# Norms around layer 0's cross attention: the factor per token moved behind the projections

**Trace summary.** The page is one execution under the profiler, slowest core; times in us unless marked ns, Lnnn a source line. Parts: engine busy times, 40 slices in busy tenths (PEclk is TensorE's granted clock), DMA queues, the critical chain, the costliest instruction groups (busy, mean ns, idle before and its releaser), DMA issues.

```text
span 2034.9 us, 35472 instructions
## 1 busy us (share of the span) xinstructions
PE 1918.8 (94%) x12620; PEld 1642.6 (81%) x12620; DVE 1113.8 (55%) x2663; ACT 830.2 (41%) x2198; POOL 887.1 (44%) x1037
## 2 busy tenths in 40 slices
PE   4999979997999999999999999998979999999998
PEld 3876767775999989888899879985458888887997
DVE  6777875666442553547676554222384766655422
ACT  2017526875211211256666423222235666652321
POOL 3340322341798999641121348840044212104884
PEclk9999988999999999999999999998989999999999
DMA  3110100010233333310000213322221000001332
GB/s 127 42 57 2 40 15 16 30 50 17 83 109 109 115 114 124 88 35 18 11 24 13 67 63 104 114 73 88 70 80 34 19 10 24 13 1 42 104 113 79
DMA packets 38190, 118.88 MB, mean 58 GB/s; under 512 B 6168, under 2 KB 10264, under 8 KB 38016
## 3 DMA queue, kind: packets, MB, share of 16 engines
q1 hardware_dynamic: 31408, 107.92, 17.3%
q10 hardware_dynamic: 6608, 8.68, 1.4%
HBM read 114.75 MB, written 1.84 MB: 57 GB/s over the span
## 4 chain that ended last, share of the span: by engine, by line
PE 82%; DVE 7%; POOL 5%; ACT 2%; issue 2%; DMA 1%; DVEq 0%; ACTq 0%; SPq 0%; POOLq 0%
PE psum L565 15%; PE psum L566 14%; PE psum L567 14%; PE psum L787 7%; PE psum L798 6%; PE psum L845 5%; PE psum L558 4%; PE psum L685 4%; PE psum L687 4%; PE psum L686 4%; POOL wl L1701 3%; DVE xc L1277 1%; DVE rstd L1262 1%; ACT probs_t L1042 1%; DVE total L1248 1%
## 5 line engine op out<-in xcount | busy, mean ns | idle before, releaser
L1701 POOL TENSOR_TENSOR wl<-raw,wh 128x256 fp32r<-128x256 f32 x656 | 518.9, 822 | 13.7
L565 PE MATMUL psum<-nh,wh 128*128 128x448 f32 x904 | 348.3, 385 | 15.3 <-DVEq L1477 8.0
L1693 POOL TENSOR_SCALAR wh<-raw 128x1024 fp32r<-128x1024 f32 x164 | 185.1, 1129 | 396.8 <-PE psum L567 158.4
L566 PE MATMUL psum<-nl,wh 128*128 128x448 f32 x904 | 336.9, 373 | 0.0
L567 PE MATMUL psum<-nh,wl 128*128 128x448 f32 x904 | 336.3, 372 | 0.0
L1042 ACT ACTIVATE probs_t<-masked_t,nmin 112x375 f32<-112x375 f32 (+1 forms) x384 | 202.6, 529 | 109.2 <-DVE nmin L1380 109.2
L1549 DVE TENSOR_TENSOR hid_l<-scr,hid_h 128x448 fp32r<-128x448 f32 x108 | 93.2, 863 | 229.0 <-ACT hid_h L1129 228.4
L565 PEld LDWEIGHTS psum<-nh,wh 128*128 128x128 f32 x904 | 174.7, 193 | 37.6 <-issue 12.5
L1380 DVE CUSTOM_DVE_ANT_0 masked_t<-psum,maskf 112x375 f32<-112x375 f32 x256 | 129.7, 544 | 116.9 <-PE psum L787 116.2
L798 PE MATMUL psum<-cst,probs_t 112*125 112x112 f32 (+1 forms) x1304 | 188.4, 274 | 3.8 <-ACT probsT_t L1069 3.4
L1069 ACT COPY probsT_t<-psum 125x336 f32<-125x336 f32 (+1 forms) x424 | 175.5, 456 | 40.4 <-PE psum L845 23.4
(11 more groups left out here) (182 smaller groups left out, 3861.9 us busy)
## 6 DMA issues: line engine op xcount, KB each, us to landing
raw<-in_walls SPq DMA_DIRECT2D x183, 512.0 KB, 3.5
raw<-in_ctxF SPq DMA_DIRECT2D x24, 375.0 KB, 3.0
ctxb<-in_ctxF ACTq DMA_DIRECT2D x8, 375.0 KB, 3.6
ctxt<-in_ctxK ACTq DMA_DIRECT2D x8, 375.0 KB
x<-in_xT ACTq DMA_DIRECT2D x2, 896.0 KB, 11.2
outT<-x SPq DMA_DIRECT2D x2, 896.0 KB, 5.1
mask<-in_kmask ACTq DMA_DIRECT2D x16, 41.0 KB, 2.6
vself<-in_tt SPq DMA_DIRECT2D x1, 448.0 KB, 6.5
```

The costliest lines, as they stand in the source:

```text
L565: nc.tensor.matmul(out, ah, bh, start=(i == 0), stop=False)
L566: nc.tensor.matmul(out, ah, bl, start=False, stop=False)
L1693: nc.gpsimd.tensor_scalar(high, src, 1.0, 1.0, ALU.mult, ALU.mult).then_inc(split_h, 1)
L1701: last = nc.gpsimd.tensor_tensor(low[cut], src[cut], high[cut].bitcast(F32), ALU.subtract)
```

**Timings so far.**

- time, median of 3 runs: 2036.79 us (2032.74 to 2040.6)
- time of the profiled execution: 2036.72 us
- its span: 2034.9 us
- mean granted TensorE clock in it: 0.977 of full speed
- PE busy: 1918.8 us (94%)
- DVE busy: 1113.8 us (55%)
- ACT busy: 830.2 us (41%)
- POOL busy: 887.1 us (44%)
- PE's share of the chain that ended last: 82%
- DVE's share of that chain: 7%
- POOL's share of that chain: 5%

**Computes.**

```python
def rms_norm(x, w):
    var = jnp.mean(x * x, axis=-1, keepdims=True)
    return w * (x * jax.lax.rsqrt(var + 1e-6))
...
hidden_states = residual + jnp.where(vm, ctx @ v_dense, ctx @ l_dense)
ci = rms_norm(hidden_states, ln_post_cross_w)              # norm 1
cq = heads(ci @ cq_w, 16, 16)
ckv = encoder_outputs @ ckv_w
...
cctx = sdpa(cq, ck, cv, causal=False)
hidden_states = hidden_states + cctx @ cdense_w
mi = rms_norm(hidden_states, ln_post_attn_w)               # norm 2
v_out = jax.nn.silu(mi @ v_gate) * (mi @ v_up) @ v_down
l_out = jax.nn.silu(mi @ l_gate) * (mi @ l_up) @ l_down
hidden_states = hidden_states + jnp.where(vm, v_out, l_out)
```

**Modification.** For norms 1 and 2 the projections get w * x, split into high and low without the factor per token. A new part "x" does this as soon as a half of x is whole: ScalarE makes `nh` as a scaled copy and squares x, VectorE makes `nl` and sums the squares. The factor 1/sqrt(mean + eps), which is the same for all features of a token, is applied to what comes out of the projection: in "cq" VectorE multiplies the PSUM tile by it into `xc`, ScalarE copies the high part and VectorE subtracts; in "mlp" VectorE multiplies the gate tile by it ahead of Silu (ScalarE read the PSUM tile itself before), and the mask that multiplied Silu's result is replaced by mask times factor (`vr2`, part "g"), which carries the factor of the up tile. Part "f" of these norms is then only the reciprocal. The hooks move: norm 1 of half 1 has its "x" behind the last tile of "dense" (its "s" was behind the first tile of "cq"), and norm 2 of half 1 spreads "x" over steps 3 to 6 of the first half of "mlp".

```diff
--- before.py
+++ after.py
@@ -150,6 +150,9 @@
          ("ln", "L3_xattn_ln_q_g", "L3_xattn_ln_q_b", 1e-5), ("ln", "L3_xattn_ln_ff_g", "L3_xattn_ln_ff_b", 1e-5)]
 
 S_PART = {"s": range(KD), "s0": range(2), "s1": range(2, KD)}
+
+LATE = (1, 2)
+X_PART = {"x": range(KD), "x0": range(1), "x1": range(1, 2), "x2": range(2, 3), "x3": range(3, KD)}
 
 
 class PoolPlan:
@@ -260,6 +263,8 @@
         kk = sb("kk", [P, 2, 2, 376], F32R)
         v1 = sb("v1", [P, 2, CH, 2 * P])
         ctxt = at("ctxt", [P, 4, CH * CC], F32, o_k)
+        rt = at("rt", [P, T], F32, o_k)
+        vr2 = at("vr2", [P, 2, HALF], F32, o_k + 4 * T)
         place[0] = max(place[0], o_k + 4 * 4 * CH * CC)
         o_c = place[0]
         ctxh = sb("ctxh", [P, 2, KC, 376], F32R)
@@ -371,6 +376,8 @@
         sq_used = sem("sq_used")
         summed_up = sem("summed_up")
         std_used = sem("std_used")
+        q_low = sem("q_low")
+        gated = sem("gated")
         normed = sem("normed")
         centred = sem("centred")
 
@@ -391,6 +398,7 @@
         ln_turn = {key: i for i, key in enumerate([o for o in order if NORMS[o[0]][0] == "ln"])}
 
         split_turn = {key: i for i, key in enumerate([o for o in order if o[0] != 5])}
+        raw_turn = {key: i for i, key in enumerate([o for o in order if o[0] != 5 and o[0] not in LATE])}
 
         def norm_done(eng, nn, half, k=KD - 1):
 
@@ -453,10 +461,10 @@
 
         SEQ = {
             "qk": [("norm", 0, 0, "s"), ("norm", 0, 0, "v"), ("table",), ("norm", 0, 0, "f")] + qk_order(parts(0, 1, s=(0, 0, 0), v=(0, 0, 1), f=(0, 0, 1))),
-            "dense": by_half(4, 1, parts(1, 0, s=(0, 3), v=(1, 0), f=(1, 1))),
-            "cq": by_half(2, 2, parts(1, 1, s=(0, 0), v=(0, 1), f=(0, 1))),
-            "cdense": by_half(4, 4, parts(2, 0, s=(1, 0), v=(1, 1), f=(1, 1))),
-            "mlp": by_half(ETILES, 1, both(spread(2, 1, 0), spread(3, 0, 1))),
+            "dense": by_half(4, 1, both(parts(1, 0, x=(0, 3), v=(1, 0), f=(1, 1)), parts(1, 1, x=(1, 3)))),
+            "cq": by_half(2, 2, parts(1, 1, v=(0, 0), f=(0, 1))),
+            "cdense": by_half(4, 4, parts(2, 0, x=(0, 3), v=(1, 0), f=(1, 1), g=(1, 1))),
+            "mlp": by_half(ETILES, 1, both(parts(2, 1, x0=(0, 3), x1=(0, 4), x2=(0, 5), x3=(0, 6), v=(0, 7), f=(0, 9), g=(0, ETILES - 1)), spread(3, 0, 1))),
             "Wq1": by_half(8, 2, parts(3, 1, a=(0, 0), m=(0, 1), s=(0, 2), v=(0, 3), f=(0, 4))),
             "Wo1": by_half(4, 1, parts(4, 0, a=(0, 3), m=(1, 0), s=(1, 0), v=(1, 1), f=(1, 2))),
             "ff1": by_half(16, 1, spread(4, 1, 0)),
@@ -472,8 +480,8 @@
         sums, sum_no = [], {}
         for name in SEQ:
             for it in SEQ[name]:
-                if it[0] == "norm" and it[3] in ("a", "s", "s0"):
-                    what = {"a": "m", "s": "v", "s0": "v"}[it[3]]
+                if it[0] == "norm" and it[3] in ("a", "s", "s0", "x", "x0"):
+                    what = "m" if it[3] == "a" else "v"
                     sums.append(({"m": "mean", "v": "var"}[what], it[1], it[2]))
                     sum_no[it[1], it[2], what] = len(sums)
         MLPS = ["mlp", "ff1", "ff3"]
@@ -504,6 +512,13 @@
                 eng.wait_ge(dense_done, half * KD + k + 1)
             else:
                 tile_done(eng, (X_OF_NORM[nn], half, k))
+
+        def x_whole(eng, nn, half):
+
+            if nn == 0:
+                x_ready(eng, nn, half, 0)
+            else:
+                x_ready(eng, nn, half, KD - 1)
 
         def norm_src(nn):
             return fused if nn == 5 else x
@@ -698,7 +713,7 @@
                     w = chunk("gu" if name == "mlp" else name, m, half)
                     src = [(nh_[:, k, hcols(half)], nl_[:, k, hcols(half)]) for k in range(KD)]
                     for e in range(2 if name == "mlp" else 1):
-                        n = begin_tile((name, half, m, e), ("act", "dve")[e])
+                        n = begin_tile((name, half, m, e), "dve" if name == "mlp" else "act")
                         blk = [slice((e * KD + k) * P, (e * KD + k + 1) * P) for k in range(KD)]
                         quads = [(w[0][:, blk[k]], w[1][:, blk[k]], *src[k]) for k in range(KD)]
                         if m == 0 and e == 0:
@@ -958,7 +973,17 @@
 
             def norm_part(nn, half, part):
                 kind, wname, bname, e = NORMS[nn]
-                if part in S_PART:
+                if part in X_PART:
+                    x_whole(act, nn, half)
+                    act.wait_ge(vec_in, 16)
+                    for k in X_PART[part]:
+                        i = turn_of[nn, half] * KD + k
+                        nc.scalar.activation(nh_[:, k, hcols(half)], x[:, k, hcols(half)], ACT.Copy,
+                                             scale=vec[:, VECS.index(wname), k:k + 1]).then_inc(nhigh, 1)
+                        if i >= 2:
+                            act.wait_ge(sq_used, i - 1)
+                        nc.scalar.activation(sq[:, i % 2, :], x[:, k, hcols(half)], ACT.Square).then_inc(sq_ready, 1)
+                elif part in S_PART:
                     for k in S_PART[part]:
                         i = turn_of[nn, half] * KD + k
                         if kind == "rms":
@@ -977,12 +1002,12 @@
                         act.wait_ge(std_used, turn_of[nn, half])
                     nc.scalar.activation(std[:, :], bank[:, 0:HALF], ACT.Sqrt,
                                          bias=eps[:, 0:1] if e == 1e-6 else eps[:, 1:2]).then_inc(emptied["act"], 1)
-                elif part[0] == "f" and nn != 5:
+                elif part[0] == "f" and nn != 5 and nn not in LATE:
 
                     for k in range(KD) if part == "f" else [int(part[1])]:
                         if k == KD:
                             continue
-                        act.wait_ge(nraw, split_turn[nn, half] * KD + k + 1)
+                        act.wait_ge(nraw, raw_turn[nn, half] * KD + k + 1)
                         if kind == "ln":
                             ins = nc.scalar.activation(nh_[:, k, hcols(half)], xc[:, k, :], ACT.Identity,
                                                        bias=vec[:, VECS.index(bname), k:k + 1])
@@ -1107,9 +1132,8 @@
 
             def cq(half, m):
 
-                n = plan.tiles["cq", half, m][0]
-                act.wait_ge(tile_ready, n + 1)
-                nc.scalar.mul(qch[:, m, hcols(half)], pool_bank(n)[:, 0:HALF], -0.25).then_inc(q_high, 1)
+                tile_done(act, ("cq", half, m))
+                nc.scalar.copy(qch[:, m, hcols(half)], xc[:, half * KC + m, :]).then_inc(q_high, 1)
 
             stage("cq", cq)
             attention(att_c0)
@@ -1132,14 +1156,13 @@
                     g = hid_no(name, half, m)
                     if name == "mlp" and m >= 1:
                         high(g - 1, scr[:, 2 + (g - 1) % 2, :])
-                    bank = empty((name, half, m, 0))
                     if name == "mlp":
-                        if g >= 2:
-                            act.wait_ge(hid_done, g - 1)
-                        nc.scalar.activation(scr[:, g % 2, :], bank[:, 0:HALF], ACT.Silu).then_inc(emptied["act"], 1)
+                        tile_done(act, (name, half, m, 0))
+                        nc.scalar.activation(scr[:, g % 2, :], scr[:, g % 2, :], ACT.Silu).then_inc(gated, 1)
                         if m == nt - 1:
                             high(g, scr[:, 2 + g % 2, :])
                     else:
+                        bank = empty((name, half, m, 0))
                         if g >= 2:
                             act.wait_ge(hid_low, g - 1)
                         nc.scalar.activation(scr[:, g % 2, :], bank[:, 0:HALF], ACT.Gelu).then_inc(emptied["act"], 1)
@@ -1234,6 +1257,27 @@
                         if k < KD - 1:
                             dve.wait_ge(chain, link(ins))
                     ins.then_inc(summed_up, 1)
+                elif part in X_PART:
+
+                    if part in ("x", "x0"):
+                        sum_free(nn, half, "v")
+                    x_whole(dve, nn, half)
+                    i = turn_of[nn, half] * KD
+                    for k in X_PART[part]:
+                        dve.wait_ge(nhigh, split_turn[nn, half] * KD + k + 1)
+                        nc.vector.scalar_tensor_tensor(nl_[:, k, cols], x[:, k, cols], w[:, k:k + 1],
+                                                       nh_[:, k, cols].bitcast(F32), ALU.mult, ALU.subtract)\
+                            .then_inc(normed, 1)
+                        dve.wait_ge(sq_ready, i + k + 1)
+                        if k == 0:
+                            ins = nc.vector.tensor_copy(total[:, :], sq[:, i % 2, :])
+                        else:
+                            dve.wait_ge(sq_used, i + k)
+                            ins = nc.vector.tensor_add(total[:, :], total[:, :], sq[:, (i + k) % 2, :])
+                        ins.then_inc(sq_used, 1)
+                    if part in ("x", "x3"):
+                        dve.wait_ge(sq_used, i + KD)
```

(36 more changed lines are left out.)

**Effect.** The kernel needs nearly the same time, 0.48% less.

| | before | changed |
|---|---|---|
| time, median of 18 runs | 2037.93 us (2029.71 to 2042.09) | 2026.55 us (2020.56 to 2033.82) |
| ratio | 1 | 0.9952, 95% interval 0.9939 to 0.9964 |
| profiled execution, span | 2034.9 us | 2024.5 us |

The ratio is 9.8 us of 2038, with an interval of 7 to 12 us. In a later comparison the changed kernel came to 0.9933 (0.9919 to 0.9947), which is 14 us (11 to 17).

The account below looks back on a forecast made before the run. TensorE was taken to bound the kernel on average, with only its waits for the norms on VectorE and ScalarE winnable. 2037 - 7.5 (norm 1) - 3 (norm 2) gave about 2026.5 us, between 2019 and 2034.

Parts of the forecast that it names:

- The larger chance, 0.52: Whole kernel: chance given to faster by over 0.5%; within 0.5% got 0.43 and slower 0.05.
- 7.5 us for norm 1: From "dense" to the first scores of the cross attention: waits for norm 1 go, 7.5 us won.
- 3 us for norm 2: Ahead of the expert layer: its first tile no longer waits for reciprocal, scaling and split, about 3 us won.
- the wait for a bank in "dense": In "dense": TensorE's 2.70 us wait and the lower clock behind it go, about 3.5 us.
- the new x part: Behind the last tile of "dense": some 5.5 us of operations ahead of evicting first keys and values, giving back the gain.
- "cq" begins where it did: Start of "cq": near 290.7 us, as before (290.40).
- Its first half: First half of "cq": ends about 2.5 us later than before, at a lower clock; the second half follows at once.
- the scores begin 7.5 us earlier: First scores of the cross attention: near 303.7 us instead of 311.21, which wins 7.5 us.
- The matmul of the mean: Norm 2, ahead of the expert layer: delayed by the x part by some 2 us.
- the wait of 2.65 us ahead of the first gate tile: Start of the expert layer: wait for reciprocal, scaling and split goes; about 3 us won with the mean's delay counted.
- The 44 multiplications: VectorE in "mlp": 44 of about 0.63 us, 28 us, off the path as the engine is less than half busy.
- The way to a slower kernel that was named: In "mlp": VectorE freeing the gate bank lengthens all 44 steps by 0.63 us, 28 us, for 2054 us; slower 0.05.

**Why the prediction was right.**

The prediction gave 2026.5 us, and 2026.55 us was measured; the ratio to the kernel before is 0.9952 (0.9939 to 0.9964), 9.8 us. That the two times agree to 0.05 us is luck: the interval alone is 5 us wide, and a second comparison gave 0.9933 (0.9919 to 0.9947), 14 us. The larger chance, 0.52, stood on a gain of over 0.5%; the first comparison has 0.48%, the second 0.67%. What counts is that the two parts of the sum, 7.5 us for norm 1 and 3 us for norm 2, held when they were taken apart, with small errors that are named below.

**The main cause.** The projections no longer wait for the factor per token. Before, TensorE could not begin the second half of the query projection ("cq") until the mean, the square root, a reciprocal of 2.95 us, the scaling and the split of 448 tokens had been done one after the other; it idled 5.12 us at the last of these waits alone. With the factor applied behind the projection, this half follows the first at once. From the last output of the self attention to the first scores of the cross attention the kernel took 50.3 us before and 43.2 us after: 4.7 us less idle time of TensorE (9.8 to 5.1 us), and 2.5 us less busy time for the same matmuls, as the granted clock was 0.88 and not 0.83. With only norm 1 changed the kernel took 2030.91 us, ratio 0.9959 (0.9943 to 0.9974), and the first scores came 7.2 us earlier, counted from the last output of the self attention. With only norm 2 changed it took 2034.05 us, ratio 0.9983 (0.9972 to 0.9994). The two ratios multiplied are 0.9942, within both intervals of the whole change. With the factor left in and only the squares and sums of norm 1's second half placed earlier, as the change places them, the ratio was 1.0001 (0.9984 to 1.0017), and the scores came 2.4 us later, 1.5 us of it by a lower clock ahead of the moved part. So placing the sums earlier does not win; leaving the factor out does.

**Norm 1, step by step.** It was said that the wait for a bank in "dense", the projection behind the self attention, goes, worth 3.5 us: the first projection of keys began 3.7 us earlier. It was said that the new x part (inputs without the factor, and squares) gives this back ahead of "cq", and that "cq" begins where it did: it began 0.2 us later, behind 4.48 us of idle time. VectorE, held up by the x part, had emptied a bank only 0.1 us before. Its first half was to end 2.5 us later than before, and ended some 3 us later. It was said that the scores begin 7.5 us earlier: 7.2 us. The way to find this was to list, for each engine, the order of its program and the three banks in turn, and to lay durations from rows beside it.

**Norm 2.** It was said to be worth 3 us, and 3.5 us came out by time (interval 1 to 6 us). Where the stage began at half clock, the first gate tile ended 23.6 to 23.8 us behind the last output of the cross attention with the new form, and 27.2 and 27.3 us behind it with the old one. The matmul of the mean came 1.6 us later than in the old form at the same clock, 2 us had been estimated; the wait of 2.65 us ahead of the first gate tile, and the shorter ones inside of it, are gone. One wait was not foreseen: the up tile of the first step waits 1.04 us for a bank, since VectorE first does the reciprocal and the two products of mask and factor.

**The 44 multiplications.** VectorE multiplies each of the 44 gate tiles by the factor. It was said that this is off the path, and it held: from the first gate tile of the expert layer to its first residual it took 159.9 us with it and without it, from there to the first residual of the second half 169.8 us with it (172.6 us in another profile, in which the clock was low for longer) and 169.3 us without; by time the ratio was 0.9934 (0.9918 to 0.995) without and 0.9933 with it. The way to a slower kernel that was named, 28 us from these operations in a stage where GpSimd and TensorE are nearly full, did not happen. The 44 operations read one operand from PSUM and one from SBUF and took 609 to 625 ns throughout, while the multiplications by mask and factor, of the same size with two SBUF operands, averaged 884 ns in the same stage. The sums of squares, which also read two SBUF operands, took 618 to 622 ns in "dense", where GpSimd had little to do, and 976 ns on average in the expert layer. This agrees with the Trainium skill, SBUF — State Buffer, section "Who interferes with whom": a VectorE instruction with two SBUF inputs contends with a GpSimd instruction that reads SBUF. An added operation with one SBUF operand is not among these, and GpSimd's splits took 287.8 us with it and 289.7 us without.

**What was missed.** The clock was not in the sum for norm 2. In the profile before, from which its 3 us were worked out, the projection behind the cross attention ran at the full clock; in all other profiles, whatever the kernel, it began at half of it, and with the old form of norm 2 the first gate tile then ended 3.8 us later. So the size of this term is luck in part: it came out because the stage usually begins at half clock with the old form too, as far as two profiles of that form and the times can show it. The full clock of that one profile would have hidden the whole gain of norm 2 from somebody who compares only two traces: 23.4 us before against 23.6 us after.

**What stays open.** Whether the x part of norm 1's second half is better placed inside of "cq". There the scores came 1.6 us earlier and the ratio was 0.9929 (0.9911 to 0.9948), whose interval overlaps with both of the changed kernel. Open too is why identical stretches differ in clock and pace from one execution to the next.

**What to carry to other kernels.**

A factor that is the same for all features of a token can be applied behind the projection; this pays where the chain from mean to reciprocal to scaling holds back the matmuls, and what it saves is read off the waits of TensorE at that place, here 7 us of 2037 for one norm and 3 for the other. What is then added must be placed with the order of the slower engine in mind: the new part idled TensorE for 4.48 us at another place, because the emptying of a bank stood behind it. For a difference of half a per cent, compare stretches between fixed events in several traces, and let runs with each part alone say what it is worth.

**What the runs showed of the hardware.**

The granted clock after a short wait did not follow from the length of the wait alone: behind the same 2.15 us of idle time TensorE went on at the full clock in one execution (0.44 us for the first matmul) and at half in another (0.71 us, then matmuls 0.37 us apart instead of 0.20). Among the waits for a split in the expert layer of one execution the clock fell at one of 2.0 us (0.83 in the 10 us from 721 us on) and stayed at 1.00 behind one of 2.3 us at 755 us; in another execution of the same kernel it stayed behind 1.7 us and fell at 3.2 us.

At a granted clock of 1.00 and with TensorE busy all the time, 150 us of the expert layer held 742 matmuls in one profile and 727 in another, of the same code.

VectorE's reciprocal of 128x448 float32 values took 2.95 us, a sum of the same size about 0.62 us where GpSimd had little to do.

The same code behind the change, some 1190 us long, took between 1189.6 and 1198.9 us in eight profiles.
